# Four transpose banks in an unrolled router pass, and normalised rows kept in DRAM for the expert items

**Trace summary.** One profiled execution on the slowest core, in us unless ns is written; L12 is line 12 of the kernel. 1 busy time (PEld: TensorE's weight loads), 2 busy tenths in 40 slices (PEclk: granted clock), 3 DMA queues, 4 the chain that ended last, 5 costly groups with the idle time before them and its releaser, 6 DMA issues. The chain is left out here.

```text
span 3570.5 us, 58942 instructions
## 1 busy us (share of the span) xinstructions
PE 2948.6 (83%) x18910; PEld 2546.8 (71%) x18926; DVE 2584.9 (72%) x6815; ACT 1577.0 (44%) x4548; POOL 959.7 (27%) x1195
## 2 busy tenths in 40 slices
PE   4767999999999999999769888898855898898830
PEld 4767888888888888888657777777733777777720
DVE  9976777777777777777667788778746556666635
ACT  5533444444444444444345666656643234444412
POOL 0002333333333333333222222222212512222145
PEclk9999999999999999999979999999967999999965
DMA  2221000000000000000100000000031024444445
GB/s 84 80 84 38 19 18 18 18 10 14 14 18 18 18 18 18 18 18 18 57 13 25 13 25 25 25 25 13 19 108 40 1 64 172 164 164 172 157 131 186
DMA packets 121378, 190.81 MB, mean 53 GB/s; under 512 B 74865, under 2 KB 77554, under 8 KB 115090
## 3 DMA queue, kind: packets, MB, share of 16 engines
q1 hardware_dynamic: 106642, 147.96, 12.5%
q0 software_dynamic: 14592, 41.04, 4.2%
HBM read 131.22 MB, written 57.75 MB: 53 GB/s over the span
## 5 line engine op out<-in xcount | busy, mean ns | idle before, releaser
L835 POOL TENSOR_TENSOR turn<-turn 128x256 f32<-128x256 f32 x272 | 200.9, 738 | 795.2 <-DVE turn L900 795.2
L430 PE MATMUL proj<-xTh,wqh 128*128 128x256 f32 x1024 | 298.0, 291 | 0.0
L432 PE MATMUL proj<-xTh,wql 128*128 128x256 f32 x1024 | 289.3, 283 | 0.0
L431 PE MATMUL proj<-xTl,wqh 128*128 128x256 f32 x1024 | 289.3, 282 | 0.0
L990 DVE TENSOR_SCALAR prob<-prob,inv 128x128 f32<-128x128 f32 (+1 forms) x512 | 254.2, 536 | 9.1
L430 PE MATMUL acc<-woh,oTh 128*128 128x512 f32 x512 | 226.3, 442 | 41.6 <-DVE oTl L980 37.4
L797 ACT ACTIVATE oTh<-oTp 128x256 fp32r<-128x256 f32 x256 | 98.4, 384 | 346.1 <-PE oTp L432 346.1
L971 DVE CUSTOM_DVE_ANT_0 prob<-sc,mask 128x128 f32<-128x128 f32 (+1 forms) x512 | 161.9, 353 | 121.5 <-PE sc L432 120.1
L1421 ACT ACTIVATE b_prob<-b_prob,b_mx 128x128 f32<-128x128 f32 (+1 forms) x512 | 227.1, 447 | 34.1 <-DVE b_mx L1599 32.7
L802 ACT ACTIVATE prob<-prob,mx 128x128 f32<-128x128 f32 (+1 forms) x512 | 226.8, 446 | 27.5 <-DVE mx L971 27.5
L840 POOL TENSOR_TENSOR ql<-turn,qh 128x256 fp32r<-128x256 f32 x240 | 177.1, 738 | 133.7 <-ACT qh L773 133.7
(11 more groups left out here) (375 smaller groups left out, 9936.7 us busy)
## 6 DMA issues: line engine op xcount, KB each, us to landing
e_wraw<-in_wexp SPq DMA_DIRECT2D x24, 1536.0 KB, 6.6
ys<-e_yb SPq DMA_DIRECT2D x23, 1024.0 KB, 5.3
h<-kout SPq DMA_DIRECT2D x16, 512.0 KB, 4.0
xs<-h SPq DMA_DIRECT2D x32, 256.0 KB, 3.2
res<-h SPq DMA_DIRECT2D x32, 256.0 KB, 3.8
h<-res SPq DMA_DIRECT2D x16, 512.0 KB, 2.8
b_x<-h SPq DMA_DIRECT2D x16, 512.0 KB, 4.0
h<-b_y SPq DMA_DIRECT2D x16, 512.0 KB, 3.1
```

Of the source, the lines that this page charges most:

```text
L430: pe.matmul(out, lhs[0], rhs[0], start=start, stop=False)
L431: pe.matmul(out, lhs[0], rhs[1], start=False, stop=False)
L432: return pe.matmul(out, lhs[1], rhs[0], start=False, stop=stop)
L835: pool.tensor_tensor(a, a, b, ALU.add).then_inc(rope_sum, 1)
```

**Old kernel.**

- median of 3 executions: 3578.44 us (3575.04 to 3580.21)
- profiled execution: 3572.54 us, span 3570.5 us
- mean granted TensorE clock: 0.951
- TensorE matmul, VectorE, ScalarE, GpSimd busy over the span: 83%, 72%, 44%, 27%
- normalising a tile of a slot on VectorE (`e_xin`<-`e_xin`,`e_ss`,`e_rms`): 92 times, mean 746 ns
- squares of a tile of a slot on ScalarE: 46 + 46 times, mean 623 and 615 ns
- high and low part of a transposed tile of an item (`e_xTh`, `e_xTl`): 124 times each, mean 592 and 686 ns
- load of 1 MB of `res`, from issue to landing: median 5.6 us
- one slot item, from the timeline: first transposes at 3099.15; rows of the next item in `xin` at 3112.7; an item takes about 21.5 us
- load of 1.5 MB of an expert's weights, from issue to landing: median 6.6 us

**Task.**

```python
def _rmsnorm(x, w, eps=EPS):
    var = jnp.mean(x * x, axis=-1, keepdims=True)
    return x * jax.lax.rsqrt(var + eps) * w
h = _rmsnorm(x, rms_weight)
ht = h.reshape(-1, d)
logits = ht @ router_w
probs = jax.nn.softmax(logits, axis=-1)
topv, topi = jax.lax.top_k(probs, K)
topv = topv / jnp.sum(topv, axis=-1, keepdims=True)
w_dense = jnp.zeros((t, e), ht.dtype).at[jnp.arange(t)[:, None], topi].set(topv)
g = jnp.einsum('td,edf->tef', ht, w_gate)
u = jnp.einsum('td,edf->tef', ht, w_up)
eo = jnp.einsum('tef,efd->ted', jax.nn.silu(g) * u, w_down)
moe = jnp.einsum('te,ted->td', w_dense, eo)
sh = jax.nn.silu(ht @ sw_gate) * (ht @ sw_up) @ sw_down
return (moe + sh).reshape(b, s, d)
```

**Modification.**

- The router pass is unrolled and turns the four tiles of a chunk into four banks (`ctp`: the two transpose banks and two of the gate and up banks). Residual loads of four chunks are issued at the start.
- Each normalised chunk is stored from its buffer to a new scratch tensor `xn` in DRAM.
- Shared items load their rows from `xn` by one DMA, and slots gather theirs from `xn`; the squares, the power and the norm of the items are gone.

The core of the diff:

```diff
-    def step(k, parity, pair):
-        fixed = isinstance(k, int)
-        for name, ahead in (("norm", 1), ("tiles", 0), ("squares", 2), ("logits", -1), ("turned", -2)):
-            if name in h and not (fixed and not 0 <= k + ahead < SHARED):
-                p = (parity + ahead) % 2
-                h[name](Chunk(k + ahead, p, pair + (parity + ahead - p) // 2))
+    def call(name, k):
+        if name in h and 0 <= k < SHARED:
+            h[name](Chunk(k))
 
     for name, k in (("squares", 0), ("norm", 0), ("squares", 1)):
-        if name in h:
-            h[name](Chunk(k, k, 0))
...
+        call(name, k)
+    for k in range(SHARED + 2):
+        call("norm", k + 1)
+        call("tiles", k)
+        call("squares", k + 2)
+        call("logits", k - 1)
+        call("turned", k - 2)
 
...
         before, this, after, next_but_one = slots
         it = Item(n, this, parity)
-        if after is not None:
-            call("norm", Item(n + 1, after, 1 - parity))
         call("gu", it, 0)
...
         call("gu", it, 1)
 
     def fixed(n):
         segment(n, n % 2, [None if not 0 <= k < ITEMS else k >= SHARED for k in range(n - 1, n + 3)])
...
     pe_passed = m.sem("e_pe_passed")
-    res_landed = [m.sem(f"e_res_landed{n}") for n in range(2)]
+    res_landed = [m.sem(f"e_res_landed{n}") for n in range(SHARED // 2)]
...
+    x_loaded = m.sem("e_x_loaded")
     g_landed = m.sem("e_g_landed")
     t_ready = m.sem("e_t_ready")
     x_hi = m.sem("e_x_hi")
             sp.dma_start(dst, src).then_inc(consts, 16)
         h3_v = h3.rearrange("b (t p) d -> p (b t) d", p=P)
 
-        def load_res(k, par):
-            sp.dma_start(res[:, bass.ds(k * ROWS, ROWS), :], h3_v[:, bass.ds(k * ROWS, ROWS), :])\
-              .then_inc(res_landed[par], 16)
-
-        load_res(0, 0)
-        load_res(1, 1)
-        sp.dma_start(wraw[:, :], w_in[E]).then_inc(raw_landed, 16)
-        with sp.Fori(0, SHARED // 2 - 1) as i:
-            for par in range(2):
-
-                sp.wait_ge(ss_done, i * 2 + (par + 1))
-                load_res(i * 2 + (par + 2), par)
+        xn_v = xn.rearrange("(t p) d -> p t d", p=P)
+
+        def load_res(k):
+            sp.dma_start(res[:, k * ROWS:(k + 1) * ROWS, :], h3_v[:, k * ROWS:(k + 1) * ROWS, :])\
+              .then_inc(res_landed[k % (SHARED // 2)], 16)
+
+        for k in range(SHARED // 2):
+            load_res(k)
+            if k == 1:
+                sp.dma_start(wraw[:, :], w_in[E]).then_inc(raw_landed, 16)
+
+        def store_xn(ch):
+            if ch.k < SHARED // 2:
+                sp.wait_ge(ss_done, ch.k + 1)
+                load_res(ch.k + SHARED // 2)
+            sp.wait_ge(c_normed, ch.k + 1)
+            sp.dma_start(xn_v[:, ch.k * ROWS:(ch.k + 1) * ROWS, :], xc[ch.parity][:, :, :])\
+              .then_inc(xn_stored[ch.parity], 16)
+
+        chunk_steps(sp, {"norm": store_xn})
+
+        def load_x(n):
+            sp.dma_start(xin[:, :, :], xn_v[:, bass.ds(n * ROWS, ROWS), :]).then_inc(x_loaded, 16)
+
+        sp.wait_ge(c_t, (SHARED - 1) * ROWS + 2)
+        sp.wait_ge(xn_stored[0], 16 * (SHARED // 2))
+        load_x(0)
+        sp.wait_ge(xn_stored[1], 16 * (SHARED // 2))
 
         def load_w(j, s):
...
 
-        item_segments(sp, {"down": after_down, "weights": after_weights})
+        def after_inputs(it):
+            if it.slot or isinstance(it.n, int) and it.n == SHARED - 1:
+                return
+            sp.wait_ge(t_ready, it.n * 4 + 4)
+            load_x(it.n + 1)
+
+        item_segments(sp, {"inputs": after_inputs, "down": after_down, "weights": after_weights})
...
                 for c in range(CD):
-                    mm = pe.transpose(tp[t % 2][:, c * P:(c + 1) * P], xc[ch.parity][:, t, c * P:(c + 1) * P],
+                    mm = pe.transpose(ctp[t][:, c * P:(c + 1) * P], xc[ch.parity][:, t, c * P:(c + 1) * P],
                                       ident[:, :])
                 mm.then_inc(c_t, 1)
 
         def logits(ch):
-            pe.wait_ge(c_lo, ch.k * ROWS + (ROWS + 2))
+            pe.wait_ge(c_lo, ch.k * ROWS + 2 * ROWS)
             pe.wait_ge(lt_read, ch.k + 1)
             for c in range(CD):
...
         def inputs(it):
-            pe.wait_ge(x_normed, it.n + 1)
+            if it.slot:
+                pe.wait_ge(g_landed, it.n * (16 * ROWS) - (SHARED - 1) * (16 * ROWS))
+            else:
+                pe.wait_ge(x_loaded, it.n * 16 + 16)
             for t in range(ROWS):
...
 
-            act.wait_ge(res_landed[ch.parity], ch.pair * 16 + 16)
-            if not isinstance(ch.k, int) or ch.k > 1:
+            act.wait_ge(res_landed[ch.k % (SHARED // 2)], ch.k // (SHARED // 2) * 16 + 16)
+            if ch.k > 1:
                 act.wait_ge(rs_done, ch.k - 1)
             for t in range(ROWS):
                 ins = act.activation(aT[ch.parity][t // 2][:, t % 2, :],
-                                     res[:, bass.ds(ch.k * ROWS + t, 1), :].rearrange("p o d -> p (o d)"),
-                                     ACT.Square, accum_out=ss[ch.parity][:, t:t + 1])
+                                     res[:, ch.k * ROWS + t, :], ACT.Square, accum_out=ss[ch.parity][:, t:t + 1])
...
         def tiles(ch):
-            if not isinstance(ch.k, int) or ch.k > 1:
+            if ch.k > 1:
                 act.wait_ge(c_lt, ch.k - 1)
             for t in range(ROWS):
                 act.wait_ge(c_t, ch.k * ROWS + (t + 3))
...
                     act.wait_ge(gu_ready, it.n * 4 - 4)
                 act.activation(xT[it.parity][0][:, :, t * P:(t + 1) * P],
                                tp[t % 2][:, :].rearrange("p (c s) -> p c s", c=CD), ACT.Copy).then_inc(x_hi, 1)
-
-        def squares_of_rows(it):
-            act.wait_ge(g_landed, it.n * (16 * ROWS) - (SHARED - 1) * (16 * ROWS))
-            act.wait_ge(x_normed, it.n)
-            act.wait_ge(d_ready, it.n * 4 - 8)
-            for t in range(ROWS):
-                ins = act.activation(aT[1 - it.parity][t // 2][:, t % 2, :], xin[:, t, :], ACT.Square,
-                                     accum_out=ss[2][:, t:t + 1])
...
+        for n in range(2):
+            pool.wait_ge(xn_stored[n], 16 * (SHARED // 2))
+
...
-                pool.indirect_dma_start(xin[:, r, :], None, rows, bass.IndirectOffsetOnAxis(idx4[:, r:r + 1], 0))\
+                pool.indirect_dma_start(xin[:, r, :], None, xn, bass.IndirectOffsetOnAxis(idx4[:, r:r + 1], 0))\
...
-        def power_of_rows(it):
-            x = ss[2]
-            pool.wait_ge(sq_done, it.n - (SHARED - 1))
-            carry_wait(pool, pool_passed)
-            pool.tensor_scalar(x[:, :], x[:, :], 1.0 / D, RMS_EPS, ALU.mult, ALU.add).then_inc(ms2_done, 1)
-            pool.wait_ge(ms2_done, it.n - (SHARED - 1))
-            pool.tensor_tensor(x[:, :], x[:, :], nh, ALU.pow).then_inc(rs2_done, 1)
-
-        item_segments(pool, {"squares": power_of_rows, "inputs": after_inputs})
+        item_segments(pool, {"inputs": after_inputs})
...
-        dve.sem_inc(c_lo, 2)
+        dve.sem_inc(c_lo, ROWS)
...
         def norm(ch):
             dve.wait_ge(rs_done, ch.k + 1)
-            if not isinstance(ch.k, int) or ch.k > 0:
+            if ch.k > 1:
                 dve.wait_ge(c_t, ch.k * ROWS - (ROWS - 2))
-            normalise(ch.k, xc[ch.parity]).then_inc(c_normed, 1)
+                dve.wait_ge(xn_stored[ch.parity], ch.k // 2 * 16)
+            for t in range(ROWS):
+                a = ch.k * ROWS + t
+                ins = dve.scalar_tensor_tensor(xc[ch.parity][:, t, :], res[:, a, :], scale[:, a:a + 1], rms[:, :],
+                                               ALU.mult, ALU.mult)
+            ins.then_inc(c_normed, 1)
 
...
-                dve.tensor_tensor(x[1][:, :, sl], tp[t % 2][:, :].rearrange("p (c s) -> p c s", c=CD),
+                dve.tensor_tensor(x[1][:, :, sl], ctp[t][:, :].rearrange("p (c s) -> p c s", c=CD),
                                   x[0][:, :, sl].bitcast(F32), ALU.subtract).then_inc(c_lo, 1)
...
-        def norm_item(it):
-            if it.slot:
-                dve.wait_ge(rs2_done, it.n - (SHARED - 1))
-                for t in range(ROWS):
-                    ins = dve.scalar_tensor_tensor(xin[:, t, :], xin[:, t, :], ss[2][:, t:t + 1], rms[:, :],
-                                                   ALU.mult, ALU.mult)
-            else:
-                if isinstance(it.n, int) and it.n == 0:
-                    dve.wait_ge(c_t, SHARED * ROWS + 2)
-                else:
-                    dve.wait_ge(t_ready, it.n * 4)
-                ins = normalise(it.n, xin)
-            ins.then_inc(x_normed, 1)
-
-        item_segments(dve, {"norm": norm_item, "inputs": inputs, "gu": gate_up, "down": down, "weights": weights})
+        item_segments(dve, {"inputs": inputs, "gu": gate_up, "down": down, "weights": weights})
```

(63 more changed lines are left out.)

**Effect.** Faster: a run takes 1.8% less time than it did.

The changed kernel takes 3517.1 us (median of 4 executions, 3512.59 to 3519.68) against 3579.32 us before (four executions; the forecast started from the first three, 3578.44); the ratio is 0.9823 (95% interval 0.9804 to 0.9843), 62 us or 1.8% less. The profiled execution has a span of 3510.8 us against 3570.5.

The account below looks back on a forecast made before the run. It took no engine as full in the router pass, where TensorE idles for VectorE's low parts, and TensorE as setting the items' pace. Savings of 15 + 23 + 3 - 1 = 40 us gave 3538 us, range 3519 to 3556.

Parts of the forecast that it names:

- That TensorE idled for the low parts with two banks: Router pass: TensorE idles 3 to 4 us a chunk while both banks wait for VectorE's low part; 23.6 us over the pass.
- 15 us for the banks: Router pass: four banks take the wait out, a chunk falls from about 10 us to 7.5 to 8, 15 us saved.
- That the stores fit in: Router pass: the added stores, 1 MB a chunk, land in about 5.6 us like loads of that size, within two chunk periods.
- the forecast's slow case: Shared queue and norms waiting for stores make a chunk 11.5 us, gathers 1 us late an item; about 3595 us; slower 0.03.
- 23 us forecast for the slots: Slot items: without norm, squares and power, TensorE's transposes start 1.1 us earlier; 1.0 us for each of 23 slots.
- Part of the wait gained comes back, and the clock pays for as much: Slot items: some of the 1.1 us turns into longer low-part waits, some clock returns from 0.97; 1.0 us a slot taken.
- Item 0: 3 us forecast: Start of the items: item 0 no longer has its norm behind the routing, 3 us saved.
- Item 1's load of 1 MB: Shared items: issued behind a weight load with 5.5 us of matmuls to cover it, it may give 1 us back.

**Why the prediction looked in the right places and came out 22 us short.**

**The main cause.** Two things in about equal parts took 62 us off. In the router pass (27.6 us, from 83.78 to 56.20) four transpose banks in place of two let TensorE, ScalarE and VectorE work on a chunk at the same time. With the unrolled pass on two banks it took 83.88 us again and the kernel 3542.7 us, 26 us more than the changed one's 3517.1 us. In the 31 items (24.9 us) and at item 0 (4.3 us) it was the work no longer done on each item's rows, and there a pair: in the slots, with ScalarE's squares alone put back the kernel took 3514.5 us, with VectorE's pass over the rows alone 3514.6 us, with both 3536.4 us. The remaining 3.3 us between the two profiled executions lie ahead of the change and are scatter.

**That TensorE idled for the low parts with two banks: right, and worth more than I read in it.** The forecast took 15 us for the banks and the pass gave 27.6. This is the step that failed, a term of the sum that was mis-sized, and it is 12.6 of the 22 us. The forecast saw a wait of 23.6 us go, named ScalarE's 6.1 us a chunk as what would bound next, and yet took 7.5 to 8 us for a chunk that had taken 10; nothing in it stands for the time between 6.1 and 7.5. The 6.1 us was itself too much, a sum of mean durations (4 squares with their accumulator reads, 4 copies, the logits) whose records overlap. In one chunk of the kernel before, at a granted clock of 0.96, the three engines were busy as follows (length; busy TensorE, its weight loads, VectorE, ScalarE, GpSimd; clock; DMA share; GB/s):

```profile
2680.70:2690.30 9.60, 5.39 (x33) 3.05 (x33) 5.42 (x10) 5.25 (x13) 1.20 (x2) 0.96 0.33 109
```

TensorE had 5.39 us of work, VectorE 5.42 and ScalarE 5.25 in 9.6 us, and the chunk took 5.2 us in the end, with TensorE and VectorE busy for 20.63 and 19.39 us of 20.80 over four chunks.

**What the two banks cost was an alternation, not only a wait.** Before, VectorE could not norm the next chunk but one until TensorE's logits and turned tiles were through, and TensorE could not go on to tiles 3 and 4 until VectorE had normed and split tiles 1 and 2, so that the two took turns. In some chunks the norm then waited further for GpSimd's power, which follows ScalarE's squares, 1.47 us before the norm at 2686.90. With two banks and the norm moved behind the chunk's own parts the pass took 71.1 us, 12.8 us less, by order alone (one execution); the banks gave the other 14.9 us. The trace's wait for the low parts, 25.8 us before and 4.5 after, accounts for 21.3 of the 27.6 us. The other 6.3 us are TensorE's own busy time, 53.2 before and 47.0 after for the same 256 instructions: it was at 1.2 GHz for more of the pass before (mean granted clock 0.79, after 0.86), with 3 to 5 us of idle time in each chunk. The forecast counted no clock in the router pass.

The Trainium skill, page "Perfetto Trace Analysis", section Optimizing Tensor Performance, says that independent matmul groups should rotate through different banks so that the engines that empty one overlap with the next group's matmuls. The trace agrees, with 83.9 us for two banks and 56.2 for four in otherwise equal passes.

**That the stores fit in: for the most part.** They were forecast to land in 5.6 us each. The eight took 11.3, 12.4, 7.2, 7.5, 4.6, 4.3, 4.2 and 5.4 us from issue to landing. The first was issued at 2643.79, while residual and weight loads kept the DMA engines full (397 GB/s at a share of 1.04 from 2641 to 2657), and VectorE went on at 2655.20, after a wait of 5.12 us, the only one for a store. The residual loads were slow in that stretch too: with four of them issued at the start, and stores between them, their median was 12.5 us, where it was 5.6 us before. With the new router pass and no stores the pass took 51.7 us, so the stores gave back 4.5 us once, where the forecast's slow case had a chunk at 11.5 us.

**The items: 23 us forecast for the slots, for a reason that the forecast had wrong.** From the first slot on the changed kernel took 27.6 us less, 25.4 of them in 22 slot periods; the eight items ahead took 2.7 us more, so that the items came to 24.9 us. The forecast said that TensorE's first transposes wait for the norm on VectorE, as the trace's releaser had it (20.6 us, 18 times), and so took the norm for the cost. With a pass of the same length (2.73 us) put back on VectorE at the same place, slot items stayed at 20.46 us and the kernel at 3514.6 us. The norm ended late only because it began late. ScalarE works in order, and its squares stood ahead of the SiLU of the item's second half. They had to wait for the gather to land (17.9 us in 18 waits over the slots). In the kernel before:

```profile
3112.69 0.63 ACT L2020 ACTIVATE e_aTh<-e_xin 128x512 fp32r<-128x512 f32 x1 [1.17 <-DMA e_xin<-h,e_idx]
...
3115.16 0.58 ACT L2028 ACTIVATE e_sg<-e_gu 128x512 f32<-128x512 f32 x1
...
3115.86 0.69 DVE L2216 TENSOR_TENSOR e_sg<-e_sg,e_gu 128x512 f32<-128x512 f32 x1 [2.71 <-ACT e_sg L2028]
...
3117.85 2.73 DVE L2243 SCALAR_TENSOR_TENSOR e_xin<-e_xin,e_ss,e_rms 128x512 f32<-128x512 f32 x4
...
3120.72 1.09 PE L1944 MATMUL e_tp<-e_ident,e_xin 128*128 128x128 f32 x8 [1.38 <-DVE e_xin L2243]
```

The squares began at 3112.69 and the SiLU at 3115.16, 16.0 us after the item's first transposes (3099.15); in the changed kernel the SiLU comes 12.7 us after them (3069.49, 3056.77). The product, the high and the low part and then the norm follow from it. With the squares alone back the last low part ended 1.95 us before the transposes; the 2.73 us of the norm don't fit in 1.95 us, and with both back TensorE waits 0.8 us in the same place. Each of the two fits alone, so removing either takes the whole wait away. That the 23 us came near is in part luck: the change took both away, and the forecast had only the norm's wait in view.

The Trainium skill, page "TensorE: Matmul & The Clock Gate", in the table that opens it, says that ScalarE's and VectorE's queues are strictly first in, first out. The trace agrees: with the squares put back, the SiLU (3097.39) follows straight on them, though the rows that they read are not transposed until 3102.02.

**Part of the wait gained comes back, and the clock pays for as much: right.** TensorE waits 22 times 1.97 us for the low part of a slot after, 43.3 us against 33.1 + 20.6 before, so only 10.4 us of waits are gone, two fifths of the 25.4 us that 22 slots gained (1.15 us each). Its busy time an instruction falls from 217 to 211 ns (390.64 / 1799, 398.23 / 1884), 0.5 us an item of 88 instructions or 11 us in all, as the mean granted clock rises from 0.98 to 1.00. The rest, about 4 us, the records don't tell. With the squares and the pass over the rows both back the clock is at 0.98 again; with either one alone it stays at 1.00. The slots now come at the pace that shared items had in the kernel before: four of them in a row were 20.47 us apart ((2884.42 - 2802.55) / 4).

**Item 0: 3 us forecast, 4.3 measured.** Its transposes began 6.1 us earlier after the start of routing, since not only the norm but also the low part of the weights (3.5 us on VectorE) had stood in front of them; 1.8 us came back, as the low part of the transposed tiles now waits behind those weights. Item 1's load of 1 MB cost no wait, where 1 us was forecast. Yet from item 0's first gate matmul to the first slot the changed kernel took 2.7 us more (147.9 and 145.2), all of it ahead of item 2's transposes (23.6 us where it took 20.7), at a granted clock of 0.86 where it was 1.00 before. Why the clock rose later there, no run shows.

Not tried: the power on GpSimd put back, and the gather from the old tensor with the rest changed. Together with the scatter they account for 0.18 us of a slot's 1.15. The trace of the kernel before has no wait of VectorE for the power in the slots, and a gather took 3.6 us from issue to landing before and 3.7 after, so neither shows as a cost.

**What to carry to other kernels.**

When two engines take turns on a pair of banks, size the gain of more banks by the busy time of each engine in one chunk at a high clock (5.4 us at most here, and 5.2 came for 10), not by the recorded wait and not by summed durations; over the whole pass TensorE's busy time, 6.7 us a chunk at a clock of 0.79, would have said too much. Try the order of the work first: it gave 12.8 us by itself. An instruction named as the last releaser may be harmless: ask what made it start late, and count the slack (here 1.95 us) before giving it the cost, for two delays that each fit in the slack can cost only together. Where that slack is short, work that waits for a DMA doesn't belong, on an engine that works in order, ahead of work whose result others wait for.

**What the hardware showed that I had not expected.**

- A gap of 1.97 us in every item of 20.47 us left TensorE's granted clock at 1.00 for 440 us; two gaps, of 1.1 us (in 18 of 22 items) and 1.5 us, in an item of 21.6 us went with 0.98, with the same matmuls in both. The longer single idle time did no harm that the records show.
- With four residual loads issued at the start and stores among them, 1 MB took 11.3 to 12.4 us to land for the first two stores and a median of 12.5 us for the loads, where a load of that size had a median of 5.6 us before; the last four stores, with no residual load issued any more, took 4.2 to 5.4 us.
- The unrolled router pass ran as long as the looped one to 0.1 us (83.88 and 83.78) on the same two banks: the loops' register and branch instructions cost nothing that shows.
